# Spacing the large transfers against the rows of maxima in a two-layer cross-attention kernel

**Trace summary.** How to read it: one execution, slowest core, us unless ns; L and a number is a source line. 1 busy time by engine, 2 the same in 40 slices (tenths; PEclk the granted TensorE clock), 3 DMA queues, 4 the chain that set the end, 5 groups by cost and what they waited for, 6 DMA issues and landing times.

```text
span 511.0 us, 7524 instructions
## 1 busy us (share of the span) xinstructions
PE 445.6 (87%) x2698; PEld 202.7 (40%) x2701; DVE 325.3 (64%) x594; ACT 301.8 (59%) x591; POOL 133.5 (26%) x217
## 2 busy tenths in 40 slices
PE   5799998999789999188997999788989999898867
PEld 4323332323223323022233232434555666575755
DVE  4567768777697778067776866757769676515210
ACT  3101567777667776056885658556768557867031
POOL 5205531334244250042223612121401021100000
PEclk9899999999999999689999999979999999999879
DMA  7871275126120038401144123733233000000000
GB/s 235 225 226 57 59 161 131 54 64 138 61 84 16 18 85 193 154 1 43 32 125 133 38 63 80 234 110 94 67 98 96 13 12 2 3 12 10 10 12 21
DMA packets 35290, 41.78 MB, mean 82 GB/s; under 512 B 4016, under 2 KB 30356, under 8 KB 34164
## 3 DMA queue, kind: packets, MB, share of 16 engines
q1 hardware_dynamic: 33052, 39.95, 28.2%
q10 hardware_dynamic: 2200, 1.33, 0.9%
HBM read 25.38 MB, written 15.60 MB: 80 GB/s over the span
## 4 chain that ended last, share of the span: by engine, by line
PE 64%; ACT 9%; DVE 8%; DMA 8%; issue 4%; SPq 4%; POOL 2%; ACTq 0%; POOLq 0%; DVEq 0%
PE sc L1114 13%; PE outp L1166 9%; PE st L1134 6%; PE misc L1279 6%; DMA stack<-mrows 5%; PE misc L1271 5%; ACT pt L980 4%; PE outp L1169 4%; PE misc L1197 4%; PE st L1140 4%; SPq L551 3%; PE misc L1190 3%; DVE mx L851 3%; PE misc L1184 3%; PE misc L1244 2%
## 5 line engine op out<-in xcount | busy, mean ns | idle before, releaser
L851 DVE TENSOR_REDUCE mx<-sc 128x1 f32<-128x512 f32 x384 | 250.0, 686 | 118.4 <-PE sc L1114 118.1
L980 ACT ACTIVATE pt<-st 128x512 f32<-128x512 f32 x256 | 146.2, 599 | 84.1 <-PE st L1134 83.1
L980 ACT ACTIVATE pt<-st,kmcol 128x512 f32<-128x512 f32 x128 | 85.8, 691 | 46.8 <-PE st L1140 46.2
L1114 PE MATMUL sc<-stack 48*128 48x512 bf16 (+1 forms) x320 | 108.7, 387 | 2.2 <-DVE mx L851 1.1
L1134 PE MATMUL st<-stack 51*128 51x512 bf16 x256 | 86.3, 388 | 17.1 <-DMA stack<-mrows 12.5
L1166 PE MATMUL outp<-pt,vs 128*9 128x512 f32 x512 | 67.8, 602 | 0.0
L1114 PEld LDWEIGHTS sc<-stack 48*128 48x128 bf16 (+1 forms) x320 | 23.3, 95 | 81.7 <-DVE mx L851 48.2
L765 POOL CAST mparts<-mx 128x16 bf16<-128x16 f32 x24 | 5.5, 230 | 177.7 <-DVE mx L851 177.2
L1134 PEld LDWEIGHTS st<-stack 51*128 51x128 bf16 x256 | 19.5, 93 | 44.0 <-ACT pt L980 23.2
L1271 PE MATMUL misc<-fT,wmlp 128*128 128x256 f32 x128 | 33.8, 399 | 3.0 <-ACT fT L1032 3.0
L1197 PE MATMUL misc<-cxT,wk 128*128 128x256 f32 x96 | 31.5, 441 | 5.2 <-DMA wk<-in_Wk 5.2
(11 more groups left out here) (93 smaller groups left out, 492.6 us busy)
## 6 DMA issues: line engine op xcount, KB each, us to landing
kd<-parts SPq DMA_DIRECT2D x48, 128.0 KB
qd<-parts SPq DMA_DIRECT2D x45, 128.0 KB
ks<-kd SPq DMA_DIRECT2D x4, 800.0 KB
stack<-kd SPq DMA_DIRECT2D x4, 800.0 KB
stack<-qd SPq DMA_DIRECT2D x6, 384.0 KB, 7.6
cxT<-in_ctxT SPq DMA_DIRECT2D x4, 512.0 KB, 4.4
wmlp<-in_mask SPq DMA_DIRECT2D x1, 2048.0 KB, 8.4
qs<-qd SPq DMA_DIRECT2D x4, 400.0 KB
```

The costliest lines, as they stand in the source:

```text
L851: dve.tensor_reduce(mx[:, n % 2, c:c + 1], sc[k % SR][:], AX.X, ALU.max, negate=True).then_inc(s_sr, 1)
L980: act.activation(pt[:, s % 3, j, :], stb[k % TR][:], ACT.Exp, bias=bias).then_inc(s_ex, 1)
L1114: ins = pe.matmul(sc[k % SR][:], left, right, start=True, stop=not more)
```

**Timings so far.**

| | before |
| --- | --- |
| time, median of 3 runs | 515.01 us (513.21 to 517.39) |
| the profiled execution's own time | 512.81 us |
| its span | 511.0 us |
| TensorE matmul busy | 445.6 us (87%) |
| VectorE busy | 325.3 us (64%) |
| ScalarE busy | 301.8 us (59%) |
| chain that ended last, by engine | PE 64%, ACT 9%, DVE 8%, DMA 8% |

**Computes.**

```python
# layer 0: 32 query heads, 8 key heads, head size 8
q, k, v = x @ Wq + bq, ctx @ Wk + bk, ctx @ Wv + bv
attn = softmax(q k^T * 8**-0.5 + mask)
x1 = layernorm(attn v @ Wo + bo + x) * gamma + beta
# layer 1: 16 heads, head size 16
q, k, v = layernorm1(x1) @ q_w + q_b, ctx @ k_w + k_b, ctx @ v_w + v_b
attn = softmax(where(key_mask, q k^T * 16**-0.5, min))
h = attn v @ cproj_w + cproj_b + x1
out = h + gelu(layernorm2(h) @ fc_w + fc_b) @ proj_w + proj_b
```

**Modification.** Reads of stacks come from one table, `reads()`: each read is moved out of slots 2 to 8 of a unit, and no two fall behind the same row of maxima. From slot `LB` = 32 on, writes of parts move out of slots 4 to 8. The clamping of the mask moves by 7 slots. Projections of later batches get other due slots. After "o" and after k0, q0, k1 and q1 a `misc` bank is given away later (2 slots and 1 slot). In the fill, dense pieces come three at a time in every third slot, and where there are none four dummy matmuls stand in that slot instead of two in each.

```diff
--- before.py
+++ after.py
@@ -99,9 +99,9 @@
 GELU_AT = (2, 3)
 
 K1_AT = (4, BATCH_SLOTS + 8, 3 * BATCH_SLOTS - 40, 3 * BATCH_SLOTS)
-DUE = {"k0": (0, 8, 76, 140), "q0": (0, 18, 90, 154), "v": (0, 44, 136, 200), "k1": (12, 112, 230, 250), "c0": (100,)}
+DUE = {"k0": (0, 8, 76, 130), "q0": (0, 18, 88, 138), "v": (0, 44, 140, 200), "k1": (12, 96, 230, 250), "c0": (100,)}
 MAX_AT = 7
-FILL = 2
+FILL, GROUP = 4, 3
 XR_AT = 8
 WRITE_AT = 6
 
@@ -183,7 +183,7 @@
 
     def finish(op, k):
         used[op] = k + 1 + (done == k)
-        bank_free[bank_of[op]] = used[op] + 2 + (FULL_AT if op[0][:2] in ("k0", "q0", "k1", "q1") else 0)
+        bank_free[bank_of[op]] = used[op] + 2 + (FULL_AT + 1 if op[0][:2] in ("k0", "q0", "k1", "q1") else 2 if op[0] == "o" else 0)
 
     k, cut, done = 0, -SPACING, None
     while small or large or now:
@@ -195,7 +195,7 @@
             finish((n, b), k)
         over = k > LAST_PV
         if k < LB:
-            credit = 1 - len(row)
+            credit = GROUP if k % GROUP == GROUP - 1 else 0
         elif k < L1_SLOT + LB:
             credit = BURST if k % BANKS == BURST_AT else 0
         else:
@@ -246,13 +246,45 @@
     return at if at < 0 else at + FULL_AT + 1 if at % UNIT_SLOTS <= 5 else UNIT_SLOTS * -(-at // UNIT_SLOTS)
 
 
+def outside(t, first, last):
+
+    while first <= t % UNIT_SLOTS <= last:
+        t += 1
+    return t
+
+
 def write_at(i):
-    return max(split_at(i) + WRITE_AT + 4 * (i > 0 and split_at(i) == split_at(i - 1)), SPLITS[i][0])
+    t = max(split_at(i) + WRITE_AT + 4 * (i > 0 and split_at(i) == split_at(i - 1)), SPLITS[i][0])
+    return t if t < LB else outside(t, 4, MAX_AT + 1)
+
+
+def reads():
+
+    first = {}
+    for b in range(1, B):
+        first[0, b] = max((b - 1) * BATCH_SLOTS + LB if b > 1 else 0, write_at(SPLIT["q0", b]) + 8)
+    for n in range(L1_FIRST, len(UNITS)):
+        _, b, u = UNITS[n]
+        c = n - L1_FIRST
+        used = n - CS + 1 if c >= CS else (B - 2 + c - 1) * NU[0] if c >= 2 else 0
+        made = max(write_at(SPLIT[key, b]) for key in ("q1", f"k1_{u}"))
+        first[1, n] = max(used * UNIT_SLOTS + LB if used else 0, made + 8 + 2 * u)
+    at, taken = {}, set()
+    for key in sorted(first, key=first.get):
+        t = outside(first[key], 2, MAX_AT + 1)
+        while (t - MAX_AT - 2) // UNIT_SLOTS in taken:
+            t = outside(t + 1, 2, MAX_AT + 1)
+        taken.add((t - MAX_AT - 2) // UNIT_SLOTS)
+        at[key] = t
+    return at
 
 
 def halves(i):
 
     return C if SPLITS[i][1][0] == "q" else 1
+
+
+READS = reads()
 
 
 def ops_at(t, names=None):
@@ -647,17 +679,6 @@
                              ones[0:NH[1], 0:LQ].unsqueeze(1).to_broadcast([NH[1], B, LQ])).then_inc(s_rows, 16)
 
 
-            def read1_at(n):
-                _, b, u = UNITS[n]
-                c = n - L1_FIRST
-                used = n - CS + 1 if c >= CS else (B - 2 + c - 1) * NU[0] if c >= 2 else 0
-                made = max(write_at(SPLIT[key, b]) for key in ("q1", f"k1_{u}"))
-                return max(used * UNIT_SLOTS + LB if used else 0, made + 8 + 2 * u)
-
-            def read0_at(b):
-                free = (b - 1) * BATCH_SLOTS + LB if b > 1 else 0
-                return max(free, write_at(SPLIT["q0", b]) + 8)
-
             def load(i, tile, src):
                 sp.dma_start(tile[:], src).then_inc(s_w[i], 16)
 
@@ -692,10 +713,10 @@
                     if at >= 0 and write_at(i) == k:
                         write(i)
                 for b in range(1, B):
-                    if read0_at(b) == k:
+                    if READS[0, b] == k:
                         read0(b, 0, UG, s_st0[b % 2])
                 for n in range(L1_FIRST, len(UNITS)):
-                    if read1_at(n) == k:
+                    if READS[1, n] == k:
                         read1(n)
 
                 for n, b in ops_at(k - 1) if k > 0 else ():
@@ -795,7 +816,7 @@
                 if k % UNIT_SLOTS == 0 and 0 < k <= SLOTS:
                     split_maxima(k // UNIT_SLOTS - 1)
                 for b in range(1, B):
-                    if k == (b - 1) * BATCH_SLOTS + 2 * UNIT_SLOTS:
+                    if k == (b - 1) * BATCH_SLOTS + 2 * UNIT_SLOTS + MAX_AT:
                         clamp(b)
                 for n, b in ops_at(k):
                     if n == "w1":
@@ -1297,7 +1318,7 @@
                         values(t - LAG - 1)
                     for n, b, a in PIECES.get(k, ()):
                         dense(n, b, a)
-                    if k < LB and not PIECES.get(k):
+                    if k < LB and k % GROUP == GROUP - 1 and not PIECES.get(k):
                         for _ in range(FILL):
                             warm()
```

**After the run.** Run time went down by 3.6%.

| | before | after |
| --- | --- | --- |
| median | 516.2 us (513.21 to 522.06, 4 runs) | 496.06 us (495.54 to 498.61, 4 runs) |
| ratio, 95% interval | | 0.9635 [0.9568, 0.9702] |
| profiled execution, its span | 512.81 us, 511.0 us | 498.61 us, 496.8 us |
| TensorE matmul busy | 445.6 us (87%) | 444.3 us (89%) |
| chain that ended last | PE 64%, DMA 8%, SPq 4% | PE 68%, DMA 5%, SPq 1% |

The ratio compares fast executions alone and leaves out the slow one of 522.06 us, so that by it the change takes off some 19 us of 515.01 us. The profiled execution after was the slowest of its four, so the two traces differ by 14.2 us only.

What follows compares the result with a forecast made beforehand. TensorE was taken to bound the kernel (445.6 us busy of 511.0) and to stall for late maxima. The terms 20 + 3 + 2 - 6 = 19 us led from 515 to 496 us; the prediction was 497 us, range 489 to 507.

Steps and rivals of the forecast that it cites:

- The stalls and their slow clock: TensorE's waits for maxima, 16 us, and the slow-clock tails behind them, some 2.5 and 1.4 us, go: 20 us gained.
- One account for both stalls: TensorE waits 11.0 us for the transfer of maxima into the stack, and 4.1 us for the same transfer in layer 1.
- That a row of maxima then meets at most a write: In the transfers into the stack, each read gets its own unit behind the maxima, leaving at most a write; no separate size.
- That the new slots for reads and writes (the spacing) do it: Stack reads moved behind the maxima were to remove 12.5 us and most of 4.1 us of TensorE's waits: 16 us.
- Banks given away later: At the transposes, it attacks 8.9 us of waiting for att to be read out of a bank; 3 us gained.
- The fill in groups: In the fill, grouping removes a few dummy matmuls where TensorE was the limit: about 2 us gained.
- Late reads in layer 1 and dense work moved back: Layer 1 reads issued at slot 9 of the unit before, with dense work moved towards the end: 6 us lost.
- stall of 5 us in five units: Slower case: late reads stall scores 5 us in each of five layer 1 units, clock falls, about 521 us.
- one large term: The 20 us gain from TensorE's waits for maxima and the slow clock behind them.
- the small terms: Later bank give-away +3 us, grouping in the fill +2 us, late layer 1 reads with moved dense work -6 us.

**Why the prediction was right, and which of its steps were not.**

The forecast was 497 us (489 to 507), the measured time is 496.06 us. The main cause of the gain is that the tiny transfers of row maxima, for which the shifted scores of a unit (8 heads, in 16 slots) wait, no longer stand behind a pile of large writes and stack reads that the same engine, SyncE, issues. TensorE had waited 11.0 us for one of them in layer 0 and 4.1 us for one in layer 1. With the new slots for reads and writes alone, and nothing else of the change, the kernel took 497.8 us against 516.15 us, and the two units that held the stalls took 15.0 and 16.2 us instead of 27.9 and 21.8.

- **The stalls and their slow clock, forecast at 20 us: right, a little less.** The two units fell by 13.3 + 4.1 = 17.4 us from the trace before to the trace after, and by 18.5 us with the new read and write slots alone. The share of the clock is real: the granted clock in the first of them rose from 0.80 to 1.00, in the second from 0.84 to 1.00. The Trainium skill ("TensorE: Matmul & The Clock Gate", section "HAM oscillation — how this bites in real kernels") describes how waits for DMA let the clock fall to 1.2 GHz; this case's trace agrees, with a granted clock of 0.50 from 210 to 215 us, during the 11 us of idleness.
- **One account for both stalls: not so.** The prediction treated the wait in layer 1 like the one in layer 0. In layer 0 the maxima were issued as soon as they were ready and took 16.28 us to land. In layer 1 they landed within 2.56 us, but were issued 8.6 us late, because SyncE took 12.79 us to issue the write ahead of them, where other such writes took 3.67 to 4.42 us. Moving that write behind the maxima removes this stall too.
- **That a row of maxima then meets at most a write: not so, and it did not matter.** With the new read and write slots alone, two writes and one stack read of 1.15 MB were issued right ahead of the layer 0 maxima, the last of them 3.2 us earlier, and TensorE did not wait. What was gone from there is two further reads, of 2.4 MB together.
- **That the new slots for reads and writes (the spacing) do it: right, but they are not alone.** The prediction gave no weight to the new due slots, the slots at which projections of later batches are made. With the whole change except that reads and writes were placed by the old rules, the kernel took 492.15 us and the unit of the long stall 14.5 us. With the due slots old as well it took 501.24 us and that unit 24.0 us. So either part clears the layer 0 stall; the due slots were tried only together with the new bank and fill rules.
- **Banks given away later, forecast at +3 us: wrong, nothing was seen.** The step that failed is the one from a wait to a gain. With the old rule put back (a bank of PSUM for dense work is given away 1 or 2 slots earlier) the kernel took 496.66 us, although TensorE, at the transposes of the row maxima, then waited 7.4 us again until VectorE had read the attention output (`att`) out of the bank. All waits of these transposes add up to 9.2 us with the old rule and to 8.8 us with the new one, where they are for other readers of the bank. From unit 16 to the end the later give-away costs 2 us or more.
- **The fill in groups, forecast at +2 us: right in cause, not seen in the time.** In the fill (the first 32 slots, where dummy matmuls keep TensorE busy) the dummy matmuls fell from 7.9 to 3.1 us of a busy TensorE, and the stretch became 3.7 us shorter, more than forecast. But with the old fill put back the kernel took 494.95 us against 495.55 us in the same job: with the new fill the later stretches were 1.6, 1.5 and 2.8 us longer, at a lower granted clock (0.962 against 0.979 in the two profiles).
- **Late reads in layer 1 and dense work moved back, forecast at -6 us: near in sum, the reads misjudged.** Of the five reads that the prediction had in mind, two are issued late, for the last two units (slots 345 and 361 instead of 340 and 352). Scores waited 0.6 us for reads in the profile after, and at most 3.0 us in the five profiles with these slots; there was no stall of 5 us in five units. The part from unit 16 to the end is 6.6 us longer after than before (179.0 against 172.4 us). The bank rule, which moves the dense work back, accounts for 2 us or more of it. The rest is open: the part took 176.3 us with the old fill and 176.6 us with reads and writes placed by the old rules, so that with the new bank rule it appears only where both are new, at a clock of 0.96 against 0.98 and 0.97.

So the total was right because one large term was right; that the small terms, forecast at 3 + 2 - 6 = -1 us, come to nearly nothing is in part luck, as the two gains did not reach the time and part of the loss came from elsewhere. All of the change and the new read and write slots alone have the same ratio within their intervals (0.9635 and 0.9639).

That transfers ahead in the queue hold up a small one fits the Trainium skill ("DMA: Bandwidth & Descriptors", section "Queues, rings and completion order"), by which each DMA engine takes the descriptors of a ring in order. In this case a transfer of maxima took 16.28 us with the pile ahead of it, and 2.2 us in the fill of the kernel after with little ahead of it. The rival, that the bandwidth as such was short, does not fit the kernel with the new read and write slots alone, in which the DMA engines are busy for 0.81 of the same unit (0.60 before) and TensorE waits for no maxima.

**What to carry to other kernels.**

When a tiny transfer that gates the main engine shares a queue with large ones, list in order what is issued ahead of it, and look both at when it was issued and at how long it then took, as either can be the late part. Moving the large ones behind it, or producing their data at other times, removes the stall, and doing both pays once (497.8 us with the one, 492.15 us with the other and the rest of the change, 496.06 us with all). A wait on an engine is worth its length only if nothing else is nearly as late: look at what the next-latest releaser is before you count it. And compare whole executions and their mean granted clocks before a local gain is credited: here a stretch became 3.7 us shorter and the total did not.

**What the runs showed of the hardware beyond this.**

SyncE issued a write of six DMAs of 128 KB within 3.67 to 4.42 us in most places of the trace before, and in 12.79 us behind 3.2 MB of reads and weights. With the new read and write slots alone it stood behind the maxima, 8.5 us after the issue of the same weights and not 3.3 us, and took 7.69 us. Large transfers ahead can thus go with late issuing of what comes behind them on the same engine, and not only with late landing.

The granted clock of TensorE was lower in the kernel whose fill leaves TensorE gaps: 0.959 to 0.976 in twelve executions, against 0.976 to 0.986 in six of the kernel that differs in the fill alone. At equal work the kernel after took 492.41 us in its execution at 0.976 and 498.61 us in the one at 0.959. Where the clock falls differs from run to run: it was 0.50 from 34 to 38 us in one profile of the kernel after and 1.00 there in the next. That the gaps cause the falls is not shown, only that the two go together; the kernel with the new fill and the old placement of transfers also reached 0.979.
